# A vision-transformer layer with a gated delta rule: ScalarE functions grouped by table, transfers on two queues, V work and PE work rearranged

**Trace summary.** How to read it: one execution, slowest core, us unless ns; L and a number is a source line. 1 busy time by engine, 2 the same in 40 slices (tenths; PEclk the granted TensorE clock), 3 DMA queues, 4 the chain that set the end, 5 groups by cost and what they waited for, 6 DMA issues and landing times.

```text
span 200.9 us, 2594 instructions
## 1 busy us (share of the span) xinstructions
PE 134.9 (67%) x932; PEld 86.8 (43%) x932; DVE 112.3 (56%) x229; ACT 101.2 (50%) x153; POOL 43.3 (22%) x63
## 2 busy tenths in 40 slices
PE   7999969917999997915998248002999964462130
PEld 3777445605566664514554037002666642230010
DVE  0111298585788984069999999920442262328172
ACT  0000765995355567689436050000999999632600
POOL 8000012002112223899100901100000012004501
PEclk9999999995799999995899856755555589655555
DMA  6998035301123233300031310421000000000102
GB/s 151 288 317 312 19 99 186 95 0 64 35 86 93 79 94 99 109 21 0 0 59 9 60 10 34 53 38 21 7 0 0 5 0 2 0 0 0 52 0 69
DMA packets 18019, 12.88 MB, mean 64 GB/s; under 512 B 11614, under 2 KB 15406, under 8 KB 18006
## 3 DMA queue, kind: packets, MB, share of 16 engines
q1 hardware_dynamic: 16956, 12.54, 22.4%
q10 hardware_dynamic: 1050, 0.17, 0.5%
HBM read 8.88 MB, written 3.83 MB: 63 GB/s over the span
## 4 chain that ended last, share of the span: by engine, by line
DVE 28%; PE 24%; ACT 17%; issue 14%; DMA 11%; SPq 2%; POOL 2%; POOLq 0%; DVEq 0%; ACTq 0%
PE PB L949 11%; DVE tmp L773 9%; DVE X L776 8%; DVE conv L707 6%; PE PB L935 5%; ACT L604 4%; PE SC L961 3%; DMA w_rows<-Wout 3%; DMA e_rows<-e_sb 3%; ACT squares L604 2%; DMA wlin_sb<-wlin 2%; ACT squares L610 2%; DMA Wt<-w_rows 2%; DMA X<-e_rows 2%; ACT conv L455 1%
## 5 line engine op out<-in xcount | busy, mean ns | idle before, releaser
L707 DVE SCALAR_TENSOR_TENSOR conv<-PB,tap_sb,conv 128x576 f32<-128x576 f32 (+2 forms) x48 | 37.8, 799 | 14.4 <-ACT conv L455 13.2
L949 PE MATMUL PB<-hT,wkq_sb 128*128 128x80 f32 (+3 forms) x132 | 38.4, 445 | 0.8 <-DVE conv L707 0.8
L949 PEld LDWEIGHTS PB<-hT,wkq_sb 128*128 128x128 f32 x132 | 21.6, 197 | 18.0 <-issue 17.1
L773 DVE SCALAR_TENSOR_TENSOR tmp<-X,cs 128x36 f32<-128x36 f32 (+17 forms) x36 | 20.2, 561 | 1.5
L356 POOL TENSOR_TENSOR squares<-KQ 128x592 f32<-128x592 f32 x8 | 9.4, 1178 | 51.1 <-ACT KQ L460 51.1
L1086 PE MATMUL PB<-wo_sb,squares 128*128 128x256 f32 (+1 forms) x40 | 16.3, 557 | 5.3 <-DVE squares L809 5.2
L776 DVE TENSOR_TENSOR X<-X,tmp 128x36 f32<-128x36 f32 (+17 forms) x36 | 18.1, 504 | 1.2
L455 ACT ACTIVATE conv<-PB,tap_sb 128x592 f32<-128x592 f32 x16 | 11.9, 748 | 12.8 <-PE PB L949 12.8
L1067 PE MATMUL PB<-Wt,wkq_sb 37*64 37x37 f32 x192 | 8.2, 298 | 14.5 <-DMA Wt<-w_rows 14.5
L961 PE MATMUL SC<-KQ 128*37 128x74 f32 x256 | 10.8, 242 | 8.0 <-ACT e_sb L466 7.4
L1067 PEld LDWEIGHTS PB<-Wt,wkq_sb 37*64 37x64 f32 x192 | 7.3, 216 | 19.4 <-issue 19.4
(11 more groups left out here) (114 smaller groups left out, 224.2 us busy)
## 6 DMA issues: line engine op xcount, KB each, us to landing
e_rows<-e_sb SPq DMA_DIRECT2D x8, 296.0 KB, 2.3
x_sb<-xT SPq DMA_DIRECT2D x12, 144.0 KB, 3.3
X<-e_rows SPq DMA_DIRECT2D x16, 85.6 KB
wkq_sb<-wk SPq DMA_DIRECT2D x4, 256.0 KB, 5.6
wkq_sb<-wq SPq DMA_DIRECT2D x4, 256.0 KB, 5.8
wlin_sb<-wlin SPq DMA_DIRECT2D x6, 128.0 KB, 3.6
wv_sb<-wv SPq DMA_DIRECT2D x1, 512.0 KB, 6.5
wg_sb<-wg SPq DMA_DIRECT2D x1, 512.0 KB, 4.2
```

The lines of the kernel that those rows point to most:

```text
L707: dve.scalar_tensor_tensor(y[:, :, d:], x[:, :, 0:T - d], tap_sb[:, i:i + 1], y[:, :, d:], ALU.mult, ALU.add).then_inc(tapped, 1)
L773: dve.scalar_tensor_tensor(part, X[:, s:s + 1, 1, s:T].broadcast_to([P, s, rows]), cs[:, s:s + 1], X[:, 0:s, 0, s:s + 1].broadcast_to([P, ...
L949: mm = pe.matmul(flat((c + 2) % 3)[:, lo:hi], wkq_sb[:, x, p, k, h * KD:(h + 1) * KD], hT[:, k, lo:hi], start=(k == 0), stop=(k == DC - 1))
```

**Timings so far.**

| | before |
|---|---|
| median of 3 runs | 203.64 us |
| the profiled execution, its own time | 202.69 us |
| its span in the profile | 200.9 us |
| mean granted TensorE clock | 0.784 of full |
| busy: PE / DVE / ACT / POOL | 134.9 / 112.3 / 101.2 / 43.3 us |
| share of the chain that ended last: DVE / PE / ACT / issue / DMA | 28 / 24 / 17 / 14 / 11 % |

**Reference program.**

```python
h = concat([cls, patches @ W_lin.T + b]) + pos                      # (16, 37, 256)
beta  = sigmoid(h @ Wb) * 2
alpha = exp(-exp(A_log) * softplus(h @ Wa + dt_bias))
q, k, v = (silu(causal_conv4(h @ W)) for W in (Wq, Wk, Wv))         # 128, 128, 64 per head
q, k = q / norm(q), k / norm(k)
for t in range(37):                                                 # per sequence and head
    S = alpha_t * (S - beta_t * (S k_t) k_t^T) + beta_t * v_t k_t^T
    o_t = S q_t
o = o * rsqrt(mean(o * o) + 1e-5) * o_norm_w * silu(h @ Wg)
h = layernorm(h + o @ Wo)
h = layernorm(h + (quantise_int8(h) @ weight_q.T) * scales + bias)
```

**Modification.**

- ACT's functions are grouped. `expA` is made first of all. Softplus' Ln and the wide Exp are gone: alpha is Exp(negA * zpos) on ACT times (1 + exp(-|z|)) ** negA on POOL, multiplied out by POOL. The square root `nk` is a power on POOL. The norms of the outputs are made with four Ln and four Exp together, twice, in six tiles instead of two; Ln and Exp write in place.
- `tap0(0)` is ahead of the copy of `z_sb`; the decay scan stands behind conv 13 on DVE.
- The E rows: the store of head h is issued before the reads of head h-1, and the last two reads are on two queues. The last `w_rows` store is issued by ACT's queue, not behind the others on SyncE's (SP).
- `v_taps(0)` and `(1)` are on DVE from PSUM, ahead of the solve; `v_adds(2)` and `(3)` are on POOL ahead of the decays. All four `v_trans` are ahead of the gate's projections.
- ACT makes `Ls[s] = cs[s] * X[.., 0, s]` for every step; DVE's first instruction of a step is a two-operand multiply.
- PE runs matmuls on zeroed data beside the solve steps 24 to 2 and during the passage through DRAM. The `out_project`s stand later.

```diff
 # GpSimd
+            def decays():
+                gp.wait_ge(alpha_act, 3)
+                gp.wait_ge(neg_a, 1)
+                gp.tensor_scalar(zexp[:, :], zexp[:, :], 1.0, None, ALU.add).then_inc(alpha_pool, 1)
+                gp.wait_ge(alpha_pool, 1)
+                gp.tensor_tensor(alpha_neg[:, :], zexp[:, :], negA[:, :].broadcast_to([P, T]), ALU.pow).then_inc(alpha_pool, 1)
...
+                gp.tensor_tensor(alpha[:, :, 1:], alpha_neg[:, 1:].unsqueeze(1).broadcast_to([P, T, T - 1]),
+                                 alpha_pos[:, 1:].unsqueeze(1).broadcast_to([P, T, T - 1]), ALU.mult).then_inc(alpha_pool, 1)
             def row_norm():
+                gp.wait_ge(solve_pre, 3)
+                gp.tensor_tensor(nk[:, :], n2c[:, :], half_c[:, :].broadcast_to([P, T]), ALU.pow).then_inc(nk_made, 1)
...
-            for h in range(H):
+            square_q(0)
+            square_q(1)
+            decays()
+            for h in range(2, H):
                 square_q(h)
-            v_taps(0)
-            v_taps(1)
+            v_adds(2)
+            v_adds(3)
             decay(2)
             decay(1)
+            decay(0)
             row_norm()
-            decay(0)
-            v_taps(2)
-            row_out(0)
-            row_out(1)
-            v_taps(3)
-            row_out(2)
-            row_out(3)
+            for j in range(NOUT - 1):
+                row_out(j)
 # ScalarE
+            def scaled_l(first, last):
+                for s in range(first, last - 1, -1):
...
+                    act.activation(Ls[:, s, 0:s], X[:, 0:s, 0, s], ACT.Copy, scale=cs[:, s:s + 1]).then_inc(l_scaled, 1)
...
+            act.activation(expA[:, :], adt_sb[:, 0:1], ACT.Exp).then_inc(adt_exp, 1)
+            tap0(0)
             act.wait_ge(z_done, 1)
             act.activation(z_sb[:, :]...).then_inc(z_copied, 1)
-            tap0(0)
...
-            act.activation(expA[:, :], adt_sb[:, 0:1], ACT.Exp).then_inc(alpha_act, 1)
             act.wait_ge(z_loaded, 16 * 4)
-            act.activation(zabs ...)
-            act.activation(ebeta ...)
-            act.activation(zexp ...)
-            act.activation(zln[:, :], zexp[:, :], ACT.Ln, bias=1.0).then_inc(alpha_act, 1)
-            tap0(6)
-            act.activation(alpha[:, :, 1:], zsp[:, 1:]..., ACT.Exp, scale=negA[:, 0:1]).then_inc(alpha_act, 1)
+            act.activation(zabs ...)
+            tap0(6)
+            act.activation(ebeta ...)
+            act.activation(zexp ...)
+            act.activation(alpha_pos[:, :], zpos[:, :], ACT.Exp, scale=negA[:, 0:1]).then_inc(alpha_act, 1)
...
+            tap0_v(0)
             silu(15)
             copy_e(6)
-            tap0_v(0)
+            tap0_v(1)
             copy_e(7)
-            shifted_v(0)
-            tap0_v(1)
-            shifted_v(1)
-            act.activation(nk[:, :], n2c[:, :], ACT.Sqrt).then_inc(nk_made, 1)
-            silu_v(0)
             tap0_v(2)
             shifted_v(2)
+            act.wait_ge(e_stored[(H - 1) % 2], 16 * H // 2)
+            x_read(act, H - 1, 1).then_inc(x_loaded, 16)
+            tap0_v(3)
+            shifted_v(3)
+            silu_v(0)
             silu_v(1)
             copy_vt(0)
-            tap0_v(3)
-            shifted_v(3)
+            scaled_l(FIRST_STEP, 28)
             copy_vt(1)
+            silu_v(2)
+            silu_v(3)
+            scaled_l(27, 24)
+            copy_vt(2)
+            scaled_l(23, 19)
+            copy_vt(3)
             gate(0, 4)
+            scaled_l(18, 15)
             gate(1, 5)
             gate(2, 6)
+            scaled_l(14, 1)
             gate(3, 7)
...
+            act.wait_ge(wout_made[NOUT - 1], 1)
+            act.dma_start(w_rows[NOUT - 1], Wout[NOUT - 1][:, :, :]).then_inc(w_stored[NOUT - 1], 16)
...
+            for i in range(6):
+                square_o(i)
+            for i in range(NPAIR):
+                log_ss(i)
             square_o(6)
+            for i in range(NPAIR):
+                inverse_root(i)
             square_o(7)
+            for i in range(NPAIR, 2 * NPAIR):
+                log_ss(i)
+            for i in range(NPAIR, 2 * NPAIR):
+                inverse_root(i)
             norm1(0)
             norm1(1)
-            log_ss(6)
-            inverse_root(6)
-            log_ss(7)
-            inverse_root(7)
 # VectorE
-                dve.scalar_tensor_tensor(part, X[:, s:s + 1, 1, s:T].broadcast_to([P, s, rows]), cs[:, s:s + 1],
-                                         X[:, 0:s, 0, s:s + 1].broadcast_to([P, s, rows]), ALU.mult, ALU.mult).then_inc(solve_step, 1)
+                dve.wait_ge(l_scaled, FIRST_STEP - s + 1)
+                dve.tensor_tensor(part, X[:, s:s + 1, 1, s:T].broadcast_to([P, s, rows]),
+                                  Ls[:, s, 0:s].unsqueeze(2).broadcast_to([P, s, rows]), ALU.mult).then_inc(solve_step, 1)
 # TensorE
-            v_trans(0)
-            v_trans(1)
+            for p in range(NPAIR):
+                v_trans(p)
             pe.wait_ge(wg_loaded, 16)
             for p in range(NPAIR):
                 from_h(4 + p, p, wg_sb)
-            v_trans(2)
...
+            for s in range(24, 1, -1):
+                pe.wait_ge(solve_step, steps_before(s))
+                keep_busy(2)          # 2 bf16 matmuls of 512 columns on zeroed data
+            pe.wait_ge(wout_made[NOUT - 1], 1)
+            keep_busy(8)
+            pe.wait_ge(w_stored[NOUT - 1], 16)
+            keep_busy(8)
```

More of the change, by code:

```diff
@@ L47 @@
 FIRST_PIECES = ((0, HTOK), (HTOK, 512), (512, NTOK))
-N_FIRST = 11 + NOUT
+N_FIRST = 12 + NOUT
 N_ZEROED = N_FIRST + 3
@@ L128, in vit_layer @@
         xs = [[sb(f"xs{d}", [P, NTOK]) for d in range(1, KS)], e_sb]
+        v_conv = [conv[(NCH + p) % 3] for p in range(3)] + [sb("v_conv3", [P, NTOK])]
         vT = [sb(f"vT{j}", [P, NSEQ * SEAT]) for j in range(2)]
@@ L134, in vit_layer @@
         gateT = sb("gateT", [P, NPAIR, NTOK])
-        osq, rsl, ssn, rs_o = [[squares[:, NPAIR + k, j * HTOK:(j + 1) * HTOK] for j in range(2)] for k in range(4)]
+        norm_tiles = squares[:, NPAIR:2 * NPAIR, :].rearrange("p q (x t) -> p (q x) t", x=2)
+        osq = [norm_tiles[:, j, :] for j in range(2)]
+        rs_o = [norm_tiles[:, 2 + j, :] for j in range(6)]
         OT = squares[:, 0:NPAIR, :]
@@ L195, in vit_layer @@
         alpha_zeroed = sem("alpha_zeroed")
+        adt_exp = sem("adt_exp")
+        neg_a = sem("neg_a")
+        zpos_made = sem("zpos_made")
+        zabs_made = sem("zabs_made")
         alpha_act = sem("alpha_act")
-        alpha_dve = sem("alpha_dve")
-        beta_act = sem("beta_act")
+        alpha_pool = sem("alpha_pool")
         beta_dve = sem("beta_dve")
@@ L206, in vit_layer @@
         e_copied = sem("e_copied")
-        e_stored = sem("e_stored")
+        e_stored = [sem(f"e_stored{x}") for x in range(2)]
         x_loaded = sem("x_loaded")
@@ L223, in vit_layer @@
         v_tapped = sem("v_tapped")
+        v_added = sem("v_added")
+        l_scaled = sem("l_scaled")
         v_silu = sem("v_silu")
@@ L301, in _ @@
             sp.dma_start(onw_sb[:, :], onw).then_inc(tail_loaded, 16)
-            for h in range(H):
[L304 to L311, removed]
+            for h in range(H + 1):
+                if h < H:
+                    sp.wait_ge(e_copied, h + 1)
+                    sp.dma_start(e_rows[h], e_sb[h % 3][:, :]).then_inc(e_stored[h % 2], 16)
+                if h > 0:
+                    sp.wait_ge(e_stored[(h - 1) % 2], 16 * ((h - 1) // 2 + 1))
+                    for par in range(2 if h < H else 1):
+                        x_read(sp, h - 1, par).then_inc(x_loaded, 16)
+            for j in range(NOUT - 1):
                 sp.wait_ge(wout_made[j], 1)
@@ L314, in _ @@
                 sp.wait_ge(w_stored[j], 16)
[L315 to L320, removed]
+                for par in range(2):
+                    w_read(sp, j, par).then_inc(w_early, 16)
+            sp.wait_ge(w_stored[NOUT - 1], 16)
+            for half in range(2):
+                w_read(sp, NOUT - 1, 0, half).then_inc(w_loaded[half], 16)
             n0 = len(GROUPS[0])
@@ L472, in tap0_v @@
                 act.wait_ge(unit_done, p + 1)
-                act.wait_ge(silu_done, NCH - 2 + min(p, 2))
-                if p > 2:
-                    act.wait_ge(v_silu, p - 2)
+                if p < 3:
+                    act.wait_ge(silu_done, NCH - 2 + p)
                 i = (p * 5 + 4) * KS + KS - 1
-                act.activation(conv[(NCH + p) % 3][:, :], unit_bank(p), ACT.Copy,
-                               scale=tap_sb[:, i:i + 1]).then_inc(conv0_made, 1)
+                act.activation(v_conv[p][:, :], unit_bank(p), ACT.Copy, scale=tap_sb[:, i:i + 1]).then_inc(conv0_made, 1)
             def shifted_v(p):
                 act.wait_ge(unit_done, p + 1)
[L482 to L485, removed]
+                if p == 3:
+                    for x in range(2):
+                        act.wait_ge(e_stored[x], 16 * H // 2)
```

(113 more changed lines are left out.)

96 lines of the change are left out of this document (39 added, 57 removed).

**After the run.** New time over old: 0.9385, so faster.

The changed kernel takes 191.15 us (median of four runs, 190.1 to 193.32) against 203.7 us; the ratio is 0.9385, interval 0.9304 to 0.9466. That is 12.5 us less, where 22 were forecast, and just outside the stated range (172 to 191). The profiled execution took 190.85 us, its span is 189.0 us, the mean granted clock 0.826.

The account below looks back on a forecast made before the run. It took PE waiting for ACT to bound the alpha section and ACT's table reloads to weigh on the outputs. 203.6 - 5 - 5.5 - 4 - 8 = 181 us; predicted 181.5, 8 times in 10 between 172 and 191.

Parts of the forecast that it names:

- 5 us from ACT's alpha section and the earlier first tap: Alpha section, 37 to 49 us: PE waits for ACT; two table loads leave and tap0(0) comes earlier, 5 us gained.
- 2 us from the overlap of stores and reads of the scores: Hand-over into the solve: stores and reads of E overlap, about 2 us gained.
- 3.5 us from the last store on another queue: Hand-over out of the solve: the last weight store, issued at once by ACT's queue instead of SP's, gains 3.5 us.
- 4 us in the solve, half from the multiply, half from V sums: Solve: plain multiply saves 36 x 57 ns = 2 us; moving POOL's V sums away saves 2 us more.
- 8 us in the outputs: Outputs, 140 to 176 us: fewer table reloads take 15.4 us off ACT, of which likeliest 8 us leave the chain.
- If the zero matmuls lift the clock, PE is not the next limit: Outputs: a condition on PE's clock, 0.60 before; if it is not lifted, only some 3 us are gained there.
- The strongest way to the other side (207 us): Solve stalls on ACT's operands, POOL's power holds decays, clock stays half, grouped norms leave PE serial: 207 us; slower given 0.02.

**Why the prediction was wrong.**

The main cause of the measured 12.5 us: the solve and the outputs. DVE's solve shrank from 41.4 to 35.6 us, and the stretch from the first output matmul to the last multiplied block from 35.4 to 29.5 us; the way of the weights through DRAM gave 1.5 us more. With the output stretch and the last store of weights put back alone the kernel took 196.73 us instead of 191.15, so 5.6 us are shown to be theirs. The solve's share is read from the traces; the V sums that the change moved out of it were not put back alone.

The forecast was 22 us, with the direction right. Point by point:

- *5 us from ACT's alpha section and the earlier first tap; this is the step that failed.* The section itself behaved: the copy of head 5's scores came 4.45 us earlier, 1.9 us of it already at head 0's (32.38 against 34.26 us), ahead of that section. The forecast then took the gain to the end without looking at what else must be ready when the solve starts. At the norms of k (`n2c`), the first thing made of the scores, it was 0 (87.16 against 87.18 us).
  - Where it went, by the trace: 2.0 us because the change had put the decay scan (3.0 us on DVE) into the way to the last scores, and another 4.6 us because ACT's copy of the last scores stands behind a V tap that waits for PE (ACT idle 5.4 us). So that copy came 2.2 us later than before the change, which the overlap of stores and reads just made up.
  - Two more things hold `n2c` at the same moment: the last read of the scores stands behind further V work on ACT, and DVE has a V tap and the casts to do until 86.5 us. With the copy alone moved ahead the kernel took 191.44 us, no change.
  - With the copy, the read and the casts all moved ahead `n2c` came 4.5 us earlier and the time was 190.73 us: DVE then waited 4.7 us for the operands scaled by ACT, a wait that the change itself brought in. With the scan moved forward as well it was 191.78 us, with that wait still in front.
  - With the same three moves and DVE scaling again for itself it was 191.46 us (1.6 us below the changed kernel by the ratios, with overlapping intervals): POOL was adding V, and each of DVE's first instructions took 1.1 to 1.3 us instead of 0.3. Only with those sums cut to one sequence of 16 (which leaves V incomplete) did it clearly fall, to 185.91 us.
  - So, apart from the scan, the gain was stopped at three places, one behind the other: what `n2c` waits for, ACT's scaled operands, POOL's sums. All three are V work, or stand behind V work, that the change placed around the start of the solve.
- *2 us from the overlap of stores and reads of the scores.* From the end of the last copy to `n2c` 8.2 us before and 6.0 after: right there, but none of it reached the end either, as it is part of the same stretch.
- *3.5 us from the last store on another queue.* Mis-sized: 1.5 us. The forecast read the landing time (3.60 us) as time in the queue. DVE finished the last weights at 131.72 us and the store began at 132.28: the queue cost 0.6 us. The rest of the 1.5 us is that store and read took 5.9 instead of 6.9 us. With the store back on SP's queue (and the old order of the outputs) it began 1.4 us after DVE's end, and the way took 8.4 us against 6.1, so in the shorter solve the move may be worth up to 2.3 us.
- *4 us in the solve, half from the multiply, half from V sums.* 5.8 us. With the old multiply put back alone the solve took 38.25 us, so the multiply gives 2.65 us and the sums the other 3.2, by subtraction. The trace before the change bears the sums out: beside one group of them (110.89 to 115.37 us) three instructions of the solve took 1.36 to 1.55 us, and the next ones 0.5 to 0.6. Both mechanisms hold, and the sums were sized too low. In the time the multiply shows less than its 2.65 us (191.78 against 191.15 us without it), a difference within the scatter: with DVE scaling for itself its wait of 0.7 us for ACT's operands is gone, and in that execution the norms came 0.8 us earlier, so that the solve ended only 1.1 us later (127.33 against 126.24).
- *8 us in the outputs.* Mis-sized: 5.9 us there, less 1.0 us behind it. The 12 loads of 1.28 us are gone (16 before, 4 after). The Trainium skill (ScalarE: Activation LUTs, What ACT_TABLE_LOAD costs) gives about 1283 ns for a load, which the trace repeats, and about 2.66 us with a drain for a change of set. Before the change the next Exp started 1.3 us after the Ln's end (143.70 to 145.01): no drain shows, and the measured price decides. In the trace two things kept the 15.4 us from showing. The first the forecast had named: the first Ln waits for six blocks. Its table load began 11.1 us after the first output matmul, against 2.5 us before the change (132.35 to 143.45, 139.37 to 141.86), while PE worked at about half clock. The second is the order of PE's list: output(7) stood behind two `out_project`s that need the first Exp, and ACT idled 5.0 us between its two groups. With only the lists of PE and DVE reordered there, the kernel took 185.38 us; by the trace 2.3 us of that lie in the stretch and 2.4 us behind it.
- *If the zero matmuls lift the clock, PE is not the next limit.* PE's other work had brought the clock to full by 104 us, and while the zero matmuls ran (117.4 to 131.0 us) it stayed there, where it was 0.63 (117 to 130 us) and 0.50 (131 to 139 us) before the change. The first 32 matmuls of the outputs took 0.7 us. Then it fell: 0.56 on the mean in the 10.7 us from 132.3 us, and PE, busy 10.5 of them, set the pace of the first six blocks. For a clock that stays down the forecast had only some 3 us; it was down in most of the outputs, and they gave 5.9. Without the grouping but with zero matmuls the clock was 0.69 to 0.91 and the stretch 34.6 us against 35.4: in the old order the clock was worth no more than 0.8 us in these two traces. The zero matmuls were not taken out alone, so what they are worth in the new order stays open.
- *The strongest way to the other side (207 us)* had four parts. ACT's operands held the solve 0.7 us and not several; POOL's power took 6.3 us, but the decay product behind it was done at 49.35 us and the scan that reads it began at 65.47; the clock did fall to half in the outputs; and 24 instructions of the `out_project`s (7.1 us) did stand on PE behind the last norms, within the 27.2 us that follow the outputs (26.2 before the change).

The Trainium skill (SBUF — State Buffer, SBUF: two separate sides) states that POOL and DVE share a port pair, that a DVE instruction with two inputs in SBUF and a POOL instruction that reads SBUF want it both, and that whichever starts first holds it for the whole instruction while the other waits. For POOL's sums the traces agree: 1.08 us for a DVE instruction on 36 elements beside sums of 1.4 us each, 0.28 us without them. For POOL's power they do not: it is one instruction of 6.3 us with two inputs in SBUF, and DVE's two-input instructions beside it took 0.3 to 0.5 us. There the measurement decides.

**What to carry to other kernels.**

Before a gain in one stage is carried to the end, list for the next stage every input and every engine that must be free, with the time at which each is ready: the gain is the smallest lead among them, and here four lists ended within a microsecond or two. When work is grouped to save switches, write down what each in-order list then does between the groups: here 5.8 us lay in two lists of other engines. A landing time is not a queue time; measure the wait from the producer's end to the issue.

**What the runs showed of the hardware.**

- A power of two tensors on POOL took 6.3 us for 128x37 elements, twice, and 0.7 to 0.9 us for 128x2 and 128x3. The two long ones were off the critical path, but each holds POOL as long as four to five V sums (1.4 us each).
- Beside a sum on POOL, DVE's instructions took up to 1.3 us on as few as 36 elements; during POOL's power (94.4 to 100.7 us, in the kernel with the earlier norms and DVE scaling for itself) they took 0.3 to 0.5 us. In these traces a busy POOL did not by itself slow DVE: its sums over 128x576 elements and its decay products over 128x504 did, its power of 128x37 did not.

```profile
94.39 6.33 POOL L405 TENSOR_TENSOR nk<-n2c,half_c 128x37 f32<-128x37 f32 x1
```

```profile
96.71 0.38 DVE L801 TENSOR_TENSOR X<-X,tmp 128x210 f32<-128x210 f32 x1
97.12 0.46 DVE L798 SCALAR_TENSOR_TENSOR tmp<-X,cs 128x232 f32<-128x232 f32 x1
```

- A filled wait did not keep the clock high for what followed. The granted clock was 1.00 beside the zero matmuls and in the stretch from 129.0 to 132.3 us, at whose end PE idled 1.4 us; in the next 10.7 us, full of output matmuls of 37 columns and square sums, it was 0.56 on the mean, near the lower of its levels (1.2 of 2.4 GHz), with PE recorded as busy for 10.5 of them.
